# Vector preparations of the tail in eight steps over eight tiles, and self-attention on 128 rows with its masks, shifts and copies on two engines

## The diff under test

VectorE's block of preparations becomes `prepare(step)`: eight steps, one each at tiles 12, 19, 26, 33, 40, 44, 46 and 47, in place of all at tile 13. The column of ones of the values' tile is set there too, and no longer in the tail. In the tail q and k stand below each other on 128 rows (two products of 128 columns in place of one of 256), so that squares, sums, roots and scaling work on 128 rows by half the columns. ScalarE masks q from the transposed bank, ahead of its load of the exponential's table, and takes the shift of the first half of the heads as the exponential's bias, in four instructions of 64 columns; the second half's shift stays on VectorE. ScalarE copies the second half of the transposed probabilities. The fillers are 10, 4, 8, 2 and 2 in place of 14, 6, 8, 3 and 2. In front of the experts the first bf16 part of x is cast straight from PSUM, and the gate's logits are formed behind the first part of the shared expert's products.

```diff
+PREPARE_AT = [START[c] + 5 for c in range(2, 7)] + [START[7] + t for t in (2, 4, 5)]
...
-        sd = w1_in[:, 0, :].rearrange("p (g m) -> p g m", g=8)
+        sd = w1_in[:, 0, 0:4 * TOK].rearrange("p (g m) -> p g m", g=4)
...
-        s_ptc = sem("self_probs_T_ready")
+        s_ptc = [sem(f"self_probs_T_{j}_ready") for j in range(2)]
...
                 act.wait_ge(s_rs, g + 1)
                 act.activation(xr[g][:, :], Y[g][:, 0:DM], ACT.Copy, scale=rs_x[:, g:g + 1]).then_inc(s_fold[1], 1)
             act.wait_ge(s_qk, 1)
-            act.activation(sq[:, :], PO[0:TOK, 0, 0:2 * DM], ACT.Square).then_inc(s_sq, 1)
+            act.activation(sq[:, :], PO[:, 0, 0:DM], ACT.Square).then_inc(s_sq, 1)
             act.wait_ge(s_ms, 1)
             act.wait_ge(s_vee, 1)
             act.activation(rroot[:, :], ms[:, :], ACT.Sqrt, bias=vee[:, 0:1], scale=1.0 / SD).then_inc(s_rt, 1)
+            act.wait_ge(s_qkT, 1)
+            for a in range(2):
+                act.activation(qm[:, a, :], PS[:, 1, 0:TOK], ACT.Copy, scale=wmask[:, a:a + 1]).then_inc(s_qm, 1)
             act.activation(dummy[:, 1:2], cst[0:1, 0:1], ACT.Exp).then_inc(s_dm, 1)
-            for j in range(2):
-                act.wait_ge(s_sd, j + 1)
-                act.activation(pe_[:, 4 * j:4 * j + 4, :], sd[:, 4 * j:4 * j + 4, :], ACT.Exp).then_inc(s_sp, 1)
+            act.wait_ge(s_sm, 1)
+            for g in range(4):
+                act.activation(pe_[:, g, :], self_scores[0][:, TOK * g:TOK * g + TOK], ACT.Exp,
+                               bias=smax[:, g:g + 1]).then_inc(s_sp, 1)
+            act.wait_ge(s_sd, 1)
+            act.activation(pe_[:, 4:8, :], sd[:, :, :], ACT.Exp).then_inc(s_sp, 1)
+            act.wait_ge(s_pt, 2)
+            act.activation(pT[:, 2:4, :], PO[:, 1, 0:256].rearrange("p (g m) -> p g m", g=2), ACT.Copy).then_inc(s_ptc[1], 1)
...
                 dve.wait_ge(s_xnT_ps, n)
+                if n == 3:
+                    dve.tensor_copy(x_part[0][:, :], PO[:, 1, 0:TOK]).then_inc(s_xp, 1)
                 dve.tensor_copy(xnT[:, 0:TOK], PO[:, 1, 0:TOK]).then_inc(s_xnT, 1)
...
+            def prepare(step):
+                if step == 0:
+                    dve.wait_ge(s_bout, 16)
+                    dve.tensor_tensor(xb[:, :], x_sb[:, :], bout_b[:, :], ALU.add).then_inc(s_dz, 1)
+                if step == 1:
+                    dve.wait_ge(s_aw, 48)
+                    dve.wait_ge(s_ones, 7)
+                    dve.tensor_copy(vm[:, :, 16], cst[:, C_MV:C_MV + 8]).then_inc(s_vm, 1)
+                    link(dve.tensor_tensor(wn[:, :], nw[:, 0:1], nw[:, 1:2], ALU.mult))
+                    link(dve.tensor_scalar(wmask[:, :], cst[:, C_ML:C_ML + 2], wn[:, 0:1], SD ** -0.5, ALU.mult,
+                                           ALU.mult))
+                if step == 2:
+                    dve.wait_ge(s_fb, 96)
+                    dve.tensor_scalar(bs2_s[:, :], bs2_b[:, :], SHARED, None, ALU.mult).then_inc(s_dz, 1)
+                if step == 3:
+                    dve.tensor_copy(sel_b[:, :], sel_sb[:, :]).then_inc(s_dz, 1)
+                if step == 4:
+                    link(dve.tensor_copy(b1_part[:, :, :], b1_sb[:, :, :]))
+                if step == 5:
+                    link(dve.tensor_tensor(b1_sb[:, :, :], b1_sb[:, :, :], b1_part[:, :, :], ALU.subtract))
+                if step == 6:
+                    for low in (32, 64):
+                        link(dve.tensor_copy(b1_part[low:low + 32, :, :], b1_sb[low:low + 32, :, :]))
+                if step == 7:
+                    dve.tensor_tensor(b1_part[64:96, :, :], b1_sb[64:96, :, :], b1_part[64:96, :, :],
+                                      ALU.subtract).then_inc(s_dz, 1)
             for n in range(NT):
                 if n in HIGH_AT and n > 0:
                     if HIGH_AT.index(n) == 3:
...
                                 running_max(c)
                 if n in MIDDLE_AT:
                     middle_w1(MIDDLE_AT.index(n))
-                if n == START[2] + 6:
-                    dve.wait_ge(s_bout, 16)
-                    dve.tensor_tensor(xb[:, :], x_sb[:, :], bout_b[:, :], ALU.add).then_inc(s_dz, 1)
-                    dve.wait_ge(s_fb, 96)
-                    dve.tensor_scalar(bs2_s[:, :], bs2_b[:, :], SHARED, None, ALU.mult).then_inc(s_dz, 1)
-                    dve.wait_ge(s_aw, 48)
-                    link(dve.tensor_tensor(wn[:, :], nw[:, 0:1], nw[:, 1:2], ALU.mult))
-                    link(dve.tensor_scalar(wmask[:, :], cst[:, C_ML:C_ML + 2], wn[:, 0:1], SD ** -0.5, ALU.mult,
-                                           ALU.mult))
-                    dve.tensor_copy(sel_b[:, :], sel_sb[:, :]).then_inc(s_dz, 1)
-                    link(dve.tensor_copy(b1_part[:, :, :], b1_sb[:, :, :]))
-                    link(dve.tensor_tensor(b1_sb[:, :, :], b1_sb[:, :, :], b1_part[:, :, :], ALU.subtract))
-                    for low in (32, 64):
-                        link(dve.tensor_copy(b1_part[low:low + 32, :, :], b1_sb[low:low + 32, :, :]))
-                    dve.tensor_tensor(b1_part[64:96, :, :], b1_sb[64:96, :, :], b1_part[64:96, :, :],
-                                      ALU.subtract).then_inc(s_dz, 1)
+                if n in PREPARE_AT:
+                    prepare(PREPARE_AT.index(n))
             dve.wait_ge(s_am, NCH - 1)
             dve.wait_ge(s_pv, NT)
...
             dve.tensor_scalar(ve[:, :], mv[:, 1:2], LN_EPS, None, ALU.add).then_inc(s_ve, 1)
             dve.wait_ge(s_ve, 2)
-            dve.tensor_scalar(vee[:, :], ve[0:TOK, :], RMS_EPS, None, ALU.mult).then_inc(s_vee, 1)
+            dve.tensor_scalar(vee[:, :], ve[:, :], RMS_EPS, None, ALU.mult).then_inc(s_vee, 1)
             dve.tensor_copy(x1[:, :], PM[0:TOK, 1, 1, 0:DM]).then_inc(s_x1, 1)
             dve.wait_ge(s_xnT_ps, 2)
             dve.tensor_copy(xnT[:, :], PO[:, 1, 0:2 * TOK]).then_inc(s_xnT, 1)
...
             dve.scalar_tensor_tensor(out=vm[:, :, 0:16], in0=v_ps.rearrange("p (g e) -> p g e", e=16),
                                      scalar=rstd[:, 0:1], in1=cst[:, C_MV:C_MV + 8, None].to_broadcast([128, 8, 16]),
                                      op0=ALU.mult, op1=ALU.mult).then_inc(s_vm, 1)
-            dve.tensor_copy(vm[:, :, 16], cst[:, C_MV:C_MV + 8]).then_inc(s_vm, 1)
             dve.wait_ge(s_rt, 1)
             link(dve.reciprocal(rr[:, :], rroot[:, :]))
             dve.tensor_tensor(qkn[:, :].rearrange("p (g d) -> p g d", d=SD),
-                              PO[0:TOK, 0, 0:2 * DM].rearrange("p (g d) -> p g d", d=SD),
-                              rr[:, :, None].to_broadcast([TOK, 2 * SH, SD]), ALU.mult).then_inc(s_qkn, 1)
-            dve.wait_ge(s_qkT, 1)
-            dve.tensor_tensor(qm[:, :, :], PO[:, 1, None, 64:128].to_broadcast([128, 2, TOK]),
-                              wmask[:, :, None].to_broadcast([128, 2, TOK]), ALU.mult).then_inc(s_qm, 1)
+                              PO[:, 0, 0:DM].rearrange("p (g d) -> p g d", d=SD),
+                              rr[:, :, None].to_broadcast([2 * TOK, SH, SD]), ALU.mult).then_inc(s_qkn, 1)
+            dve.wait_ge(s_qkT, 2)
             for j in range(2):
                 dve.tensor_tensor(km[:, 4 * j:4 * j + 4, :], PO[:, 1, None, 128:192].to_broadcast([128, 4, TOK]),
                                   cst[:, C_MR + 4 * j:C_MR + 4 * j + 4, None].to_broadcast([128, 4, TOK]),
                                   ALU.mult).then_inc(s_km, 1)
-            for j in range(2):
-                g = slice(4 * j, 4 * j + 4)
-                S = self_scores[j].rearrange("p (g m) -> p g m", g=4)
-                dve.wait_ge(s_ss, j + 1)
-                link(dve.tensor_reduce(smax[:, g], S, AX.X, ALU.max))
-                dve.tensor_tensor(sd[:, g, :], S, smax[:, g, None].to_broadcast([128, 4, TOK]),
-                                  ALU.subtract).then_inc(s_sd, 1)
-            for j in range(2):
-                dve.wait_ge(s_pt, j + 1)
-                src = PS[:, 1, 0:256] if j == 0 else PO[:, 1, 0:256]
-                dve.tensor_copy(pT[:, 2 * j:2 * j + 2, :], src.rearrange("p (g m) -> p g m", g=2)).then_inc(s_ptc, 1)
+            by_head = [S.rearrange("p (g m) -> p g m", g=4) for S in self_scores]
+            dve.wait_ge(s_ss, 1)
+            dve.tensor_reduce(smax[:, 0:4], by_head[0], AX.X, ALU.max, negate=True).then_inc(s_sm, 1)
+            dve.wait_ge(s_ss, 2)
+            link(dve.tensor_reduce(smax[:, 4:8], by_head[1], AX.X, ALU.max))
+            dve.tensor_tensor(sd[:, :, :], by_head[1], smax[:, 4:8, None].to_broadcast([128, 4, TOK]),
+                              ALU.subtract).then_inc(s_sd, 1)
+            dve.wait_ge(s_pt, 1)
+            dve.tensor_copy(pT[:, 0:2, :], PS[:, 1, 0:256].rearrange("p (g m) -> p g m", g=2)).then_inc(s_ptc[0], 1)
             dve.wait_ge(s_so, 1)
             O = PO[:, 0, 0:8 * 17].rearrange("p (g e) -> p g e", e=17)
             link(dve.reciprocal(rsum[:, :], O[:, :, 16]))
...
             dve.wait_ge(s_pj, 1)
```

(43 more changed lines are left out.)

## The program it belongs to

```python
def _layernorm(x, axis=-1, eps=1e-05): ...
def xattn(x, context, Wq, Wk, Wv, Wout, bout):      # x 1x64x128, context 1x6272x96, 8 heads of 128
    qh, kh, vh = heads(x @ Wq), heads(context @ Wk), heads(context @ Wv)
    sim = jnp.einsum('hid,hjd->hij', qh, kh) * 128 ** -0.5
    mean = jnp.mean(sim, axis=-1, keepdims=True)
    attn = jax.nn.softmax((sim - mean) * 1.5 + mean, axis=-1)
    return merge(jnp.einsum('hij,hjd->hid', attn, vh)) @ Wout + bout
def attn(x, Wq, Wk, Wv, Wo, qn_w, kn_w):            # 16 heads of 8
    q = rms_norm(heads(x @ Wq.T), qn_w)             # x * rsqrt(mean(x*x) + 1.19e-7) * w
    k = rms_norm(heads(x @ Wk.T), kn_w)
    a = jax.nn.softmax(jnp.einsum('bhnd,bhmd->bhnm', q, k) * 8 ** -0.5, axis=-1)
    return merge(jnp.einsum('bhnm,bhmd->bhnd', a, heads(x @ Wv.T))) @ Wo.T
def ffn(x, Wg, W1, b1, W2, b2, Ws1, bs1, Ws2, bs2): # 8 experts of 512, two per token
    vals, idx = jax.lax.top_k(jax.nn.softmax(x @ Wg, axis=-1), 2)
    cw = scatter(idx, vals / (vals.sum(-1) + 1e-9))
    y = jnp.einsum('tef,efh->teh', jax.nn.silu(jnp.einsum('th,ehf->tef', x, W1) + b1), W2) + b2
    return jnp.einsum('te,teh->th', cw, y) + 0.1 * (jax.nn.silu(x @ Ws1 + bs1) @ Ws2 + bs2)
x = x + xattn(_layernorm(x), ctx_768, ...)
x = x + attn(_layernorm(x), ...)
x = x + ffn(_layernorm(x), ...)
```

## Where the time went without the edit

| | |
|---|---|
| median time | 144.43 us (144.38 to 144.96) |
| profiled execution, its time | 144.2 us |
| its span | 142.4 us |
| TensorE busy | 134.0 us (94%) |
| VectorE busy | 80.2 us (56%) |
| ScalarE busy | 61.5 us (43%) |
| GpSimd busy | 54.2 us (38%) |
| share of the chain that ended last | PE 87%, DVE 9%, issue 1% |
| q and k product, 256 columns from 128 rows (L999) | 0.70 us |
| last addition of the sums (L694) begins, after 5.48 us without work for VectorE | 109.63 us |
| first product of the experts' hidden layer (L1063) begins | 127.84 us |

### One profiled run, no edit

How to read it: one execution, slowest core, us unless ns; L and a number is a source line. 1 busy time by engine, 2 the same in 40 slices (tenths; PEclk the granted TensorE clock), 3 DMA queues, 4 the chain that set the end, 5 groups by cost and what they waited for, 6 DMA issues and landing times.

```text
span 142.4 us, 2211 instructions
## 1 busy us (share of the span) xinstructions
PE 134.0 (94%) x821; PEld 90.0 (63%) x821; DVE 80.2 (56%) x154; ACT 61.5 (43%) x116; POOL 54.2 (38%) x51
## 2 busy tenths in 40 slices
PE   6989999999999399999999999999999999999992
PEld 2677966566566156666666566665553766669990
DVE  5346456486439994478576825742311557557541
ACT  3184762733472044636642772557435242003400
POOL 8345532481033077189248808555400010010510
PEclk9997899999999959999999999999999999999999
DMA  4999999966003200214204020000000000000000
GB/s 139 341 354 303 257 345 424 307 156 197 2 2 96 76 5 0 74 32 140 74 0 155 16 74 5 2 0 0 0 0 0 0 5 0 0 0 5 5 2 9
DMA packets 5578, 12.81 MB, mean 90 GB/s; under 512 B 960, under 2 KB 1888, under 8 KB 5440
## 3 DMA queue, kind: packets, MB, share of 16 engines
q1 hardware_dynamic: 5280, 12.04, 27.1%
q10 hardware_dynamic: 288, 0.64, 1.5%
HBM read 12.64 MB, written 0.03 MB: 89 GB/s over the span
## 4 chain that ended last, share of the span: by engine, by line
PE 87%; DVE 9%; issue 1%; ACT 0%
PE PO L920 28%; PE PS L904 8%; PE PM L873 8%; PE PS L908 8%; PE PS L905 8%; PE PM L1063 4%; PE PM L965 3%; PE PM L833 3%; DVE m_pair L617 2%; PE PO L926 2%; PE PM L884 2%; PE PO L1071 1%; PE PS L1071 1%; PE PM L988 1%; DVE bs_s L674 1%
## 5 line engine op out<-in xcount | busy, mean ns | idle before, releaser
L920 PE MATMUL PO<-p,val 128*97 128x512 f32 x98 | 50.7, 601 | 0.0
L526 ACT ACTIVATE p<-PS 128x512 f32<-128x512 f32 x49 | 29.2, 596 | 42.3 <-PE PS L908 42.3
L617 DVE TENSOR_REDUCE m_pair<-PM 128x1 fp32r<-128x896 f32 (+2 forms) x32 | 30.9, 973 | 28.1 <-PE PM L873 28.0
L873 PE MATMUL PM<-ctx_hi,q_hi 96*128 96x448 f32 (+2 forms) x64 | 25.8, 490 | 3.3 <-DVE m_pair L617 3.3
L904 PE MATMUL PS<-q_hi,ctx_lo 96*128 96x512 f32 x49 | 27.7, 566 | 0.0
L873 PEld LDWEIGHTS PM<-ctx_hi,q_hi 96*128 96x128 f32 x64 | 11.6, 194 | 16.0 <-issue 11.8
L920 PEld LDWEIGHTS PO<-p,val 128*97 128x97 f32 x98 | 16.4, 167 | 6.4 <-issue 1.1
L905 PE MATMUL PS<-q_lo,ctx_hi 96*128 96x512 f32 x49 | 19.8, 405 | 0.0
L908 PE MATMUL PS<-q_hi,ctx_hi 97*128 97x512 f32 x49 | 19.8, 405 | 0.0
L450 POOL TENSOR_TENSOR w_part<-w_rest,w_part 128x512 bf16<-128x512 f32 x9 | 10.5, 1161 | 22.6 <-DVE w_part L631 22.6
L419 POOL TENSOR_TENSOR ctx_lo<-ctx,ctx_hi 96x896 fp32r<-96x896 f32 (+2 forms) x8 | 14.9, 1862 | 7.7 <-DVE ctx_hi L610 4.9
(11 more groups left out here) (186 smaller groups left out, 151.2 us busy)
## 6 DMA issues: line engine op xcount, KB each, us to landing
w_in<-in_w SPq DMA_DIRECT2D x8, 256.0 KB, 3.1
w_sb<-in_w SPq DMA_DIRECT2D x1, 2048.0 KB, 7.8
val<-in_ctx_n SPq DMA_DIRECT2D x6, 339.5 KB, 3.6
ctx<-in_ctx_t SPq DMA_DIRECT2D x6, 336.0 KB, 7.2
w_sb<-in_wout SPq DMA_DIRECT2D x1, 512.0 KB, 6.7
w_sb<-in_wqk_t ACTq DMA_DIRECT2D x1, 448.0 KB, 3.4
w_sb<-in_wqk_t SPq DMA_DIRECT2D x1, 448.0 KB, 4.6
w_sb<-in_wv_t SPq DMA_DIRECT2D x1, 384.0 KB, 5.7
```

The source lines that it names most:

```text
L526: act.activation(p32[n % RP][:, :], PS[:, n % 2, :], ACT.Exp).then_inc(s_ex, 1)
L617: dve.tensor_reduce(place[:, b:b + 1], PM[:, 1 - b % 2, :, 0:TILE * SIZES[c] // 2], AX.XY, ALU.max).then_inc(s_mr, 1)
L873: last = pe.matmul(PM[:, 1 - b % 2, j, 0:half], q_hi[0][0:CD, 128 * b:128 * b + 128], ctx_hi[c % RHI][0:CD, half * j:half * j + half], sta ...
L920: pe.matmul(PO[0:CD + 1, c % 2, :], val32[c % RV][:, t, :], p32[n % RP][:, :], start=(t == 0), stop=(t == SIZES[c] - 1)).then_inc(s_pv, 1)
```

## On the chip

The edit saved 4.4% of the run time.

The changed kernel took 139.77 us (median of 10 runs, 137.53 to 142.45), the kernel before 144.88 us (median of 10, 144.17 to 145.68). The ratio is 0.9562, with a 95% interval of 0.951 to 0.9614: faster by 4.4%. The profiled execution took 139.69 us, with a span of 137.9 us against 142.4.

The account below looks back on a forecast made before the run. The prediction took the kernel as bound by TensorE nearly throughout (87% of the chain that ended last), except at VectorE's tile 13 block. Its terms summed as 144.43 - 4.37 - 0.65 = 139.4 us, range 138.5 to 141.0 us.

Parts of the forecast that it names:

- The stop and its half clock: Tiles 13 to 15: TensorE's stall with its slow clock costs 4.37 us; eight short steps should leave none of this.
- The last three steps: VectorE's last three preparation steps: they fall ahead of a pause of 5.48 us.
- Four fewer fillers: Tail, from the q and k product to the transposes: four fewer of fourteen fillers give 0.48 us.
- the shorter product: Tail: half the columns of a 0.70 us product give perhaps 0.2 us.
- the tail gives about 0.65 us: Tail: a gain of about 0.65 us, kept to the values' sums.
- The fillers stand in TensorE's queue: Tail, q and k product to transposes: VectorE's and ScalarE's chain is shortened, but fillers stand in the queue; gain 0.48 us.
- The load of the exponential's table: Tail: the 1.28 us load, behind q's masks, ends near 119.1 us, about where the first shift is ready.
- Casting x sooner: In front of the experts: gives nothing, as the second part comes no sooner.
- The way to end slower: Steps stall several chunks and fewer fillers let the tail's clock fall: 146 us; slower by over 0.5% had chance 0.02.

## Looking back

### Why the prediction was right

The main cause is the preparations' place. In the kernel before, one block on VectorE at tile 13 stood ahead of the reductions of maxima; TensorE, which needs the banks that they free, stood still for 2.47 us and then ran at half clock (granted clock 0.50 between 50 and 52 us) for some three microseconds. From tile 13 to tile 15 it took 7.88 us, and in the changed kernel 3.54. With only the preparations moved, the kernel took 140.21 us in place of 144.8, with these tiles at 3.53 us and the tail (from the last addition of the sums to the experts' 192 products) at its old length, 18.99 us.

- *The stop and its half clock cost 4.37 us, and short steps in VectorE's pauses leave none of it.* Right: 4.34 us measured, and no new wait for the maxima. The cost has two pieces. Tile 14 came 50.58 - 45.52 = 5.06 us behind tile 13 in place of 1.97, so 3.09 us late; that holds the stop and the first slow products (0.60 and 0.63 us in place of 0.40). Tile 15 took 2.82 us in place of 1.57, another 1.25 at half clock. With the block put back into the changed kernel the clock fell later, and the pieces part cleanly: tile 14 was 51.91 - 47.15 = 4.76 us behind tile 13, so the stop cost 2.79 us, and tiles 15 and 16 took 4.76 us in place of 3.13, so the half clock cost 1.63. With a block of four steps at tile 13, TensorE stopped for 1.21 us, tile 14 was 1.47 us late and the clock stayed full.
- *The last three steps fit into the pause ahead of the last addition.* Right, with much to spare: even with all eight steps at tile 47 VectorE waited 1.15 us for TensorE, and the kernel took 139.89 us. What counts is that nothing stands ahead of the maxima; eight steps are one way to do that.
- *Four fewer fillers (products that only keep TensorE busy) give 0.48 us in front of the transposes of q and k, and the shorter product perhaps 0.2.* The first part held, the second missed. Ten fillers took 1.25 us where fourteen took 1.69, 0.44 less, and counted from the last addition the transposes came 7.66 - 7.17 = 0.49 us sooner. The product of q and k did let the next one start 0.17 us sooner (0.37 us behind it in place of 0.54), but the product of v then took 0.49 in place of 0.38 us, and the fillers began only 6.04 - 5.99 = 0.05 us sooner.
- *So the tail gives about 0.65 us, kept to the values' sums.* The direction was right and the size too low: 0.82 us. What was not counted comes behind the transposes. The scores came 0.71 us sooner in all (8.09 us behind the last addition in place of 8.80), with the masks on two engines and two fewer fillers; TensorE then waited 0.35 us for ScalarE's masks. The values' products came 0.90 us sooner in all (11.40 in place of 12.30), and their longer run leaves 0.83 at the reciprocal of the sums, of which 0.82 reaches the experts. ScalarE's bias is not what helped the first half of the heads: their probabilities were transposed 2.26 us behind the scores in place of 2.10, as the exponential in four instructions took 0.88 us in place of 0.42. The second half came 2.75 us behind the scores in place of 2.89, since its maxima no longer stand behind a subtraction on VectorE. No run takes these parts one by one.
- *The fillers stand in TensorE's queue, so their number sets when the transposes begin.* Shown, in one execution each: with the old numbers of fillers in the new tail it took 18.63 us in place of 18.18, and the new numbers in the old tail gave 18.97 in place of 19.00. The new numbers are not the best ones either, by the rows: in the changed kernel q and k were ready at 112.89 us and the transposes began 0.28 us later, where an idle TensorE took 0.05. Still fewer fillers were not run.
- *The load of the exponential's table, now behind the masks of q, ends about when the first shift is ready.* Nearly: it ended 0.08 us after the first half's maxima, and with the small exponential behind it ScalarE began the real ones at 115.42, 0.20 us after the 115.22 at which the maxima were there. It was on the chain for 1.28 us. The Trainium skill, "ScalarE: Activation LUTs", section "What ACT_TABLE_LOAD costs", gives about 1283 ns for the load, and the trace agrees with 1.28 us; of the further drain of about 1380 ns that it states this trace shows none, since the masks end at 114.00, the load begins at 114.02 and the next activation at 115.31.
- *Casting x sooner gives nothing.* Right: counted from the last addition, the gain was 0.83 us ahead of the last normalisation and 0.82 us at the 192 products.
- *The way to end slower: stops in several chunks, and a clock that falls in the tail for want of fillers.* Neither came: no wait for the maxima is left, and the granted clock was 1.00 between 106 and 138 us.

The sum, 4.37 + 0.65 = 5.02 us, met 4.34 + 0.82 = 5.16 us, and the forecast of 139.4 us met 139.77. That the medians agree so well has luck in it, since the start-up alone moves single executions by more than a microsecond. The forecast's ratio, 139.4 / 144.43 = 0.965, is that of the medians; the measured ratio of 0.9562 (0.951 to 0.9614) stands for a larger gain, and the rows between fixed instructions do not show where the rest of it comes from.

### What to carry to other kernels

Work that nobody waits for still delays what stands behind it in its engine's queue: place it by the queue's slack, read as the time from the end of the instruction behind it that another engine waits for to the moment that engine needs it (in the changed kernel the reduction ended at 45.09 us and TensorE needed its banks at 46.92, so 1.8 us, and 3.23 us of work put there cost 1.47), and not by the engine's share of busy time. A stop of the bound engine may cost more than its length (2.47 us of stop cost 4.34 here), so read the tiles behind it too. Fillers are part of the queue: when the work beside them gets shorter, their number has to follow; fewer of them alone gave nothing here.

### What the runs showed of the hardware

- A stop of 2.47 us (2.54 with the block put back into the changed kernel) was followed by half clock in each of the three traces that show one; one of 1.21 us was not. It need not follow each time: of four executions with the block put back, one had a mean granted clock of 1.00 over the whole program (142.15 us; no trace of it was kept). In the profile with the block put back the granted clock was 0.50 from 54 to 56 us, and score products of 512 columns took 0.63 us there in place of 0.40. The Trainium skill, "TensorE: Matmul & The Clock Gate", section "What's actually happening", names two levels, 1.2 and 2.4 GHz. The trace agrees: the granted clock was 0.50 or 1.00 where a whole stretch ran at one level.
- The half clock did not begin with the restart: with the block put back, TensorE went on at 50.94 us, and the granted clock was 1.00 between 50 and 52 us, 0.68 between 52 and 54 and 0.50 between 54 and 56. In the kernel before it went on at 49.25 us, and the clock was 0.95 between 48 and 50 us and 0.50 between 50 and 52.
- The same program starts unevenly. Between 8 and 20 us the mean granted clock was 0.86 in the profiled executions of the kernel before and of the changed one, 0.72 with the preparations alone, and 1.00 in the one with fewer fillers in the old tail, where no instruction of that stretch differs. From the projection of the queries to the third score product of the same early tile it took 20.79 - 7.55 = 13.24 us at 0.86 and 19.72 - 7.80 = 11.92 us at 1.00. That is 1.3 us between executions, more than the tail's whole gain, so such a part is measured in the trace, between two fixed instructions, and not by a few times.
- VectorE and GpSimd hold each other up, either way round. The scaling of the sums takes 0.68 us alone. It took 2.07 us from 76.15 in the changed kernel, while GpSimd ended the context's low part (to 76.55) and then formed the rest of a weight (76.51 to 77.68). In the kernel before, the scaling at 54.35 kept its 0.68 us, and the GpSimd subtraction that had begun at 53.90 took 2.15 us in place of 1.17; VectorE's cast of the context's high part ran beside it too, until 54.43. The Trainium skill, "GPSIMD Engine Reference", section "1. Specifications", says that GpSimd's interfaces to SBUF are shared with VectorE and that its contention is with VectorE's instructions in a 2-port mode or with two SBUF inputs; the scaling of the sums has two such inputs, and the trace agrees.
- That made the old block longer. The scaled bias of the shared expert took 1.31 us in it, beside GpSimd's difference of maxima, and 0.21 us in its new place. The whole block took 48.07 - 42.33 = 5.74 us at tile 13, and 105.10 - 100.68 = 4.42 us at tile 47, with no GpSimd instruction beside it. So an estimate from these rows is that 1.3 us of the old block, and as much of the stop, came from GpSimd.
